# A graph-attention edge pass that keeps running sums by slot, and a tail that gathers two expert rows per node

## The edit

Three things. (1) TensorE multiplies each slot's one-hot matrix once with the three parts side by side (60 columns) in place of three times with 20; a bank holds eight slots (one side), and VectorE adds the three parts when it takes a side out into a room in SBUF. (2) The slot sums are no longer added to their buckets one by one: a scan runs through the 16 slots of a step, going on where a slot has the bucket of the slot before it, and after the last step the bucket sums are picked from the last slot of each bucket (25 copies, their columns read into registers two at a time). The columns are computed while the edges are sorted, ahead of this stage. (3) In the tail, three of the five groups get only their two chosen experts: GpSimd gathers the rows by an index made from the ranks (30 indirect DMAs), and VectorE makes two multiply-adds a tile and not four. With this the order within a step changes: messages, parts and one-hot matrices of a slot set are made at the start of its own step, and not in the step before; the scores of the next set are made after the first output copy, not before it.

```diff
-        y_d = dram("expert_outputs", [NE, P, NT * D])
+        y_d = dram("expert_outputs", [NE, P, KEPT * D])
...
-        gat_bkt = sb("gat_bkt", [1, ESTEPS * WORDS], i32)
+        gat_pick = sb("gat_pick", [1, PICKS], i32)
+        gat_same = sb("gat_same", [P, ESTEPS, STEP + 1])
...
-                step(V.tensor_copy(self.at_f[:, :, 0:STEP], self.table[0:1, 64:64 + GSLOTS].rearrange("p (n k) -> p n k", k=STEP)))
+                step(V.tensor_copy(self.bkt_f[:, :], self.table[:, 64:64 + GSLOTS]))
-                at = self.at_f[:, :, :].rearrange("p n (w k) -> p (n w) k", k=4)
-                for k in (2, 1, 0):
-                    step(V.scalar_tensor_tensor(at[:, :, k], at[:, :, k + 1], 32.0, at[:, :, k], ALU.mult, ALU.add))
-                V.tensor_copy(gat_bkt[:, :], at[:, :, 0])
+                V.tensor_tensor(self.same[:, 1:GSLOTS], self.bkt_f[:, 1:GSLOTS], self.bkt_f[:, 0:GSLOTS - 1], ALU.is_equal)
+                cols = self.col_i[:, :, :].rearrange("p n k -> p (n k)")
+                step(V.tensor_scalar(self.col_f[:, :], self.end[:, :], -1.0, 0.0, ALU.add, ALU.max))
+                V.tensor_copy(gat_same[:, :, 1:STEP + 1], self.same[:, :].rearrange("p (n k) -> p n k", k=STEP))
+                step(V.tensor_copy(cols[:, 0:NT], self.col_f[:, :]))
+                step(V.tensor_scalar(cols, cols, 4, None, ALU.logical_shift_right))
+                step(V.tensor_copy(self.col_g[:, :], cols[:, 0:NT]))
+                step(V.scalar_tensor_tensor(self.col_f[:, :], self.col_g[:, :], float(SEGW - STEP), self.end[:, :], ALU.mult, ALU.add))
+                V.tensor_scalar(self.col_g[:, :], self.fit[:, :], 0.5, None, ALU.is_gt)
+                step(V.tensor_scalar(self.col_f[:, :], self.col_f[:, :], float(SEGW), None, ALU.add))
+                step(V.tensor_tensor(self.col_f[:, :], self.col_f[:, :], self.col_g[:, :], ALU.mult))
+                step(V.tensor_copy(cols[:, 0:NT], self.col_f[:, :]))
+                step(V.tensor_scalar(self.col_i[:, :, 1], self.col_i[:, :, 1], 13, None, ALU.logical_shift_left))
+                V.tensor_tensor(gat_pick[:, :], self.col_i[0:1, :, 0], self.col_i[0:1, :, 1], ALU.bitwise_or)
                 dve.drain()
 
...
+                seg_room = t("gat_seg_room", [P, (ESTEPS + 1) * SEGW])
+                seg = seg_room[:, :].rearrange("p (n w k) -> p n w k", n=ESTEPS + 1, w=TW)
+                goes_on = t("gat_goes_on", [P, TW, STEP + 1])
...
-                    slot_sums = ps[:, 0:STEP * TW].rearrange("p (k w) -> p k w", w=TW)
+                    sides = (range(0, STEP // 2), range(STEP // 2, STEP))
+                    slot_parts = ps[:, 0:STEP // 2 * PARTS * TW].rearrange("p (k n) -> p k n", n=PARTS * TW)
...
-                        def reload(g):
-                            sp.dma_start(y_of[g], y_d[:, :, g * (GT * D):(g + 1) * (GT * D)].rearrange("e p n -> p e n")).then_inc(s_ym[g], 16)
-
                         sp.wait_ge(s_hot, ESTEPS)
                         sp.wait_ge(s_gd, ESTEPS)
-                        sp.wait_ge(s_mv, ESTEPS * PARTS)
-                        reload(0)
-                        sp.wait_ge(s_mm, ESTEPS + 1)
-                        reload(2)
-                        sp.wait_ge(s_a, STEPS * KF)
-                        reload(3)
-                        sp.wait_ge(s_mixed, GT)
-                        reload(1)
+                        sp.wait_ge(s_mv, ESTEPS * (PARTS + 1))
+                        sp.dma_start(y_0, y_d[:, :, 0:GT * D].rearrange("e p n -> p e n")).then_inc(s_y0, 16)
...
+                        pool.wait_ge(s_idx, 1)
+                        pool.wait_ge(s_mm, 2 * ESTEPS)
+                        pool.wait_ge(s_u, 16 * (NG - 1) * NE)
+                        for g in (2, 3, 1):
+                            if g == 3:
+                                pool.wait_ge(s_a, STEPS * KF)
+                            for j in range(2):
+                                for k in range(GT):
+                                    pool.indirect_dma_start(
+                                        out=pair_of[g][:, j, k * D:(k + 1) * D], out_offset=None,
+                                        in_=y_d.rearrange("e p (t d) -> (e p t) d", d=D),
+                                        in_offset=bass.IndirectOffsetOnAxis(ap=y_row[:, j, g * GT + k:g * GT + k + 1], axis=0)).then_inc(s_yg[g], 16)
...
-                                    if m == 1 and not (final and e >= ELAST - 2):
+                                    if m == 0 and not (final and e >= ELAST - 2):
                                         act.wait_ge(s_msg, n + 1)
                                         put(e, (n + 2) * STEP)
...
-                        def add_up(n, count):
-
-                            dve.wait_ge(s_mm, count)
-                            for w in range(WORDS):
-                                word = dve.value_load(gat_bkt[0:1, bass.ds(n * WORDS + w, 1)], min_val=0, max_val=(1 << 20) - 1)
-                                bkt = [word % 32, (word // 32) % 32, (word // 1024) % 32, word // 32768]
-                                for k in range(4 * w, min(4 * w + 4, STEP)):
-                                    b = nc.s_assert_within(bkt[k % 4], 0, NT - 1, skip_runtime_bounds_check_because="a slot's bucket is one of NT")
-                                    to = flat_sums[:, bass.ds(b * TW, TW)]
-                                    dve.drain()
-                                    last = V.tensor_tensor(to, to, slot_sums[:, k, :], ALU.add)
-                            last.then_inc(s_add, 1)
+                        run = lambda at: seg[:, bass.ds(at, 1), :, :].rearrange("p n w k -> p (n w) k")
+
+                        def take(n, side):
+
+                            dve.wait_ge(s_mm, 2 * n + side + 1)
+                            V.tensor_reduce(run(n + 1)[:, :, 1 + sides[side].start:1 + sides[side].stop],
+                                            slot_parts.rearrange("p k (q w) -> p w k q", q=PARTS), AX.X, ALU.add).then_inc(s_add, 1)
+
+                        def add_up(n):
+
+                            V.tensor_copy(goes_on[:, :, :], gat_same[:, bass.ds(n, 1), :].to_broadcast([P, TW, STEP + 1]))
+                            V.tensor_copy(run(n + 1)[:, :, 0], run(n)[:, :, STEP])
+                            dve.drain()
+                            flat = seg_room[:, bass.ds((n + 1) * SEGW, SEGW)]
+                            V.tensor_tensor_scan(flat, goes_on[:, :, :].rearrange("p w k -> p (w k)"), flat, 0.0, ALU.mult, ALU.add)
+                            dve.drain()
+
+                        def pick_sums():
+
+                            for c in range(PICKS):
+                                w = dve.value_load(gat_pick[0:1, c:c + 1], min_val=0, max_val=(1 << 26) - 1)
+                                at = [w % 8192, w // 8192]
+                                for k in range(min(2, NT - 2 * c)):
+                                    col = nc.s_assert_within(at[k], 0, ESTEPS * SEGW + STEP, skip_runtime_bounds_check_because="the last slot of a bucket, or none")
+                                    V.tensor_copy(sums[:, 2 * c + k, :], seg_room[:, bass.ds(col, TW, STEP + 1)])
+                            dve.drain()
 
...
+                        def moving(g, e, first=False):
                             n = g * NE + e
+                            messages(e, n)
                             if first:
                                 dve.sem_inc(s_add, 1)
                             else:
-                                add_up(n - 1, n + 1)
-                            if more:
-                                scores(e + 1, n + 1, g * 32 + 16 * ((e + 1) // 2 + 1))
-                            last_group = not ahead
-                            if not last_group:
+                                add_up(n - 1)
+                            for q in range(PARTS):
+                                split(q)
+                            one_hots(n)
+
+                        def edge_step(g, e, more, ahead, first=False):
+                            n = g * NE + e
+                            moving(g, e, first)
+                            if ahead:
                                 dve.wait_ge(s_free, n + 1)
                             for k in range(GT):
-                                copy_out(g, e, k, y_first[:, e, :] if last_group else yo[:, e % 2, :])
+                                copy_out(g, e, k, yo[:, e % 2, :] if ahead else y_first[:, e, :])
                                 if k == 0 and more:
-                                    one_hots(e + 1, n + 1)
+                                    scores(e + 1, n + 1, g * 32 + 16 * ((e + 1) // 2 + 1))
                                 if k == 1 and ahead:
-                                    dve.wait_ge(s_gd, n + 1)
-                                    lookups(e, n + 2, g * 32 + 16 * (e // 2 + 2))
-                                if k == 2 and more:
-                                    messages(e + 1, n + 1)
```

(94 more changed lines are left out.)

173 lines of the change are left out of this document (91 added, 82 removed).

## What the kernel has to compute

```python
e = jax.nn.leaky_relu(a_src[src] + a_dst[dst], negative_slope=0.2)
ee = jnp.exp(e - e_max[dst])
denom = jax.ops.segment_sum(ee, dst, num_segments=M)
msg = h[src] * (ee / (denom[dst] + 1e-16))[:, :, None]
agg = jax.ops.segment_sum(msg, dst, num_segments=M)      # M = 2048, 32768 edges
...
topk_s, topk_i = jax.lax.top_k(scores, 2)                # of 4 experts
w = jax.nn.softmax(topk_s, axis=-1)
for ei in range(4):
    g = jnp.where(topk_i == ei, w, 0.0).sum(-1)
    hh = jax.nn.gelu(x @ W1[ei] + b1[ei], approximate=False)
    out = out + g[..., None] * (hh @ W2[ei] + b2[ei])
```

## The kernel as it stood

| what | before |
|---|---|
| time, median of 3 runs (lowest to highest) | 2148.38 us (2145.76 to 2148.72) |
| the profiled execution: its time, its span | 2144.49 us, 2142.7 us |
| busy over the span: PE, DVE, ACT, POOL | 1678.4, 1148.7, 782.8, 1119.6 us |
| stage from 829 to 1215 us (GpSimd issues the 288 gathers): busy PE, DVE, POOL | 338.05, 191.08, 297.66 of 386.00 us |
| 1215 to 1247 us (the last steps with edges): busy PE, DVE | 31.79, 13.13 of 32.00 us |
| 1247 to 1290 us (two last experts, gates): busy PE, DVE | 37.68, 33.38 of 43.00 us |
| 1290 to 1357 us (tail: mixing, linear layer): busy PE, DVE, ACT | 40.09, 52.97, 35.19 of 67.00 us |

### Profiler output for the unedited kernel

The page is one execution under the profiler, slowest core; times in us unless marked ns, Lnnn a source line. Parts: engine busy times, 40 slices in busy tenths (PEclk is TensorE's granted clock), DMA queues, the critical chain, the costliest instruction groups (busy, mean ns, idle before and its releaser), DMA issues. The chain is left out here.

```text
span 2142.7 us, 29096 instructions
## 1 busy us (share of the span) xinstructions
PE 1678.4 (78%) x6406; PEld 1048.0 (49%) x6406; DVE 1148.7 (54%) x3398; ACT 782.8 (37%) x2168; POOL 1119.6 (52%) x1140
## 2 busy tenths in 40 slices
PE   0367777777779973899999996679999899945997
PEld 0145544444444462677777774334334343324776
DVE  6666655555544343455555469455555555573434
ACT  0069998888815272222222225200000000022221
POOL 1477777777740004777777500477777777720000
PEclk9789999999999955999999997765555655557999
DMA  4233333333320021222222632233333333311000
GB/s 140 57 104 105 105 105 104 105 104 105 105 61 2 1 90 45 53 52 73 54 70 57 57 142 75 86 106 105 105 105 105 105 105 104 105 29 45 25 12 23
DMA packets 88447, 168.01 MB, mean 78 GB/s; under 512 B 29907, under 2 KB 53188, under 8 KB 88388
## 3 DMA queue, kind: packets, MB, share of 16 engines
q0 software_dynamic: 49536, 113.12, 20.8%
q1 hardware_dynamic: 38852, 54.25, 7.5%
HBM read 146.31 MB, written 20.98 MB: 78 GB/s over the span
## 5 line engine op out<-in xcount | busy, mean ns | idle before, releaser
L778 POOL DMA_INDIRECT mp_rows<-rows_table,mp_idx x840 | 809.2, 963 | 427.6 <-issue 278.5
L827 PE MATMUL mp_ps<-mp_rows,mp_hot 128*128 128x257 f32 x1680 | 738.8, 544 | 220.6 <-DMA mp_rows<-rows_table,mp_idx 164.9
L827 PEld LDWEIGHTS mp_ps<-mp_rows,mp_hot 128*128 128x128 f32 x1680 | 340.5, 243 | 609.6 <-DMA mp_rows<-rows_table,mp_idx 403.8
L811 DVE TENSOR_TENSOR acc<-acc,mp_ps 128x257 f32 x840 | 355.2, 423 | 345.7 <-PE mp_ps L827 193.0
L1370 POOL DMA_INDIRECT gat_edge_room<-gat_src_table,gat_ix x288 | 297.7, 1034 | 111.4 <-issue 84.1
L797 DVE TENSOR_SCALAR mp_hot<-iota,mp_drel 128x128 f32<-128x128 f32 x864 | 211.4, 307 | 125.5 <-issue 122.7
L753 ACT COPY mp_drel<-slot_dst 128x3 f32 (+1 forms) x280 | 52.0, 186 | 541.0 <-PE mp_ps L827 453.6
L1766 PE MATMUL ex_ps<-ex_w,ex_hh 128*128 128x256 f32 x800 | 200.8, 396 | 26.1 <-DVE ex_yo L1514 25.9
L1751 PE MATMUL ex_ps<-acc,H 128*128 (+1 forms) x640 | 193.4, 447 | 1.4 <-ACT ex_hh L1399 1.3
L1766 PEld LDWEIGHTS ex_ps<-ex_w,ex_hh 128*128 128x128 f32 x800 | 147.2, 193 | 47.6 <-DVE ex_yo L1514 29.9
L685 PE MATMUL es_table<-es_cum,es_onehot 128*128 128x288 f32 x520 | 148.3, 408 | 0.0
(11 more groups left out here) (396 smaller groups left out, 1579.6 us busy)
## 6 DMA issues: line engine op xcount, KB each, us to landing
mp_rows<-rows_table,mp_idx POOLq DMA_INDIRECT x840, 2.7
expert_outputs<-ex_yo SPq DMA_DIRECT2D x16, 640.0 KB, 3.4
gat_edge_room<-gat_dst_rows SPq DMA_DIRECT2D x18, 512.0 KB, 3.7
gat_edge_room<-expert_outputs SPq DMA_DIRECT2D x3, 2560.0 KB, 8.9
gat_edge_room<-gat_src_table,gat_ix POOLq DMA_INDIRECT x288, 2.4
rows_table<-H SPq DMA_DIRECT2D x5, 640.0 KB, 3.9
rows_table<-ex_w SPq DMA_DIRECT2D x5, 640.0 KB, 3.3
X<-in_x SPq DMA_DIRECT2D x1, 3072.0 KB
```

The lines of the kernel that those rows point to most:

```text
L778: pool.indirect_dma_start(out=rows[:, k, 0:D], out_offset=None, in_=rows_d, in_offset=bass.IndirectOffsetOnAxis(ap=idx[:, k:k + 1], axis=0 ...
L811: last = nc.vector.tensor_tensor(to, to, ps[:, (u % 2) * UNIT + k, 0:RW], ALU.add)
L827: last = nc.tensor.matmul(ps[:, (u % 2) * UNIT + k, 0:RW], hot[:, u * UNIT + k, :], rows[:, u * UNIT + k, :], start=True, stop=True)
```

## Expected

The prediction took GpSimd's indirect DMAs to set the pace from 829 to 1215 us and VectorE the end from 1247 us. Its terms, -2.1 + 1.5 + 5.7 + 2.7 - 13.0 = -5.2 us, gave 2143.5 us, range 2133 to 2154.

## On the chip

About level: a run takes 0.18% less time than it did.

| | before | after |
|---|---|---|
| time, median of 12 runs each (lowest to highest) | 2146.14 us (2143.07 to 2148.84) | 2142.36 us (2139.53 to 2145.73) |
| ratio to before, 95% interval | | 0.9982 (0.9974 to 0.9989) |
| profiled execution, span | 2142.7 us | 2140.1 us |

The change is worth 3.8 us (2146.14 - 2142.36). The page's rows that answer to the earlier trace rows (line, operation, count | busy, mean ns | idle before) show the gathers as they were: 297.8 us busy with a mean of 1034 ns, as before.

What follows compares the result with a forecast made beforehand.

Steps and rivals of the forecast that it cites:

- GpSimd's gathers pace the edge pass: 829 to 1215 us: 288 indirect DMAs on GpSimd set the pace, 382 us; VectorE's 50.4 + 122.2 us of additions come off waiting.
- New holds on GpSimd by the scan and the added copies: Beside the gathers: added copies and the scan may hold GpSimd as the one-hot matrices do, in small; 1.5 us charged.
- The end of the edge pass: Stretch up to 1215 us: scores behind the first copy give back one output tile, about 2.1 us.
- The bucket sums: From 1247 us: side, scan (2.3 us) and 25 picked copies (about 13 us) replace additions of 9.6 us; 5.7 us more.
- Indices and shares: After 1247 us on VectorE: ranks, indices and shares add some ten short instructions, 2.7 us.
- The tail: Three groups lose two of four multiply-add rounds: six rounds of 2.07 us and their waits, 13 us less.
- The gathered rows: For the three groups: 30 gathers at about 1.3 us start some 16 us before first use, should be just in time.
- The two edge terms: In the edge pass: -2.1 us for one output tile and +1.5 us for holds on GpSimd by copies and scan.
- The case with the largest chance: Whole kernel: faster than the kernel before, chance 0.47.
- the case within 0.2%: Whole kernel: time within 0.2% of the kernel before, chance 0.32.

## Review

### Why the prediction was right, and where two of its terms were not

The main cause of the outcome: in the tail (from the last output copy of the experts to the last result of the linear layer) three of five groups of tiles mix two experts' rows and not four, and that ends 8.1 us earlier than it did (66.5 us before, 58.4 after the change). Alone on the kernel before it took the time from 2144.52 to 2139.75 us (ratio 0.9973, 0.9964 to 0.9983). The measured gain of the whole change is 3.8 us of 2146.14. It is not larger because the sums are now picked with 13 register loads in the place where VectorE sets the pace (12.0 us, 6.0 more from copy to copy), and because ranks, indices and shares take 2.35 us more. These two eat the 4.0 us that the last edge steps gave and part of the tail's.

- The forecast was 2143.5 us from 2148.38, 4.9 less, in a range of 2133 to 2154; it came out at 2142.36 from 2146.14, 3.8 less. The terms of the forecast add up to -5.2 us, which gives 2143.2 and not the 2143.5 that was written. The start was a median of three runs, 2.2 us above that of twelve, so the closeness of the two times is partly luck.
- The claim that GpSimd's gathers pace the edge pass, so that freeing VectorE and TensorE of most of the slot sums is worth nothing there: right. They were 297.7 us of busy time before and 297.8 after, the last one starts at 1214.05 and 1214.37 us, and GpSimd never stands longer than 0.31 us between two of them. Two runs only moved instructions of VectorE about, with all its work unchanged. With the next scores put back ahead of the first output copy, in the changed kernel, the gathers took 304.4 us, and the kernel was 9.4 us slower than the change by the ratios. With scores and one-hot matrices made later, in the kernel before, they took 311.4 us, and the kernel was 10.0 us slower than the one before. Kernels with the same order of the edge pass differ among themselves by up to 2.5 us of gathers (297.8, 298.1 and 300.3). What holds GpSimd in this stretch is what the stretch costs.
- New holds on GpSimd by the scan and the added copies, forecast at +1.5 us: the mechanism was right and its net effect was luck. In the changed kernel 13 gathers beside the scan are longer by 3.1 us in all, and 15 beside the taking out of the sides by 2.1. But the one-hot matrices, at their new place, lengthen gathers by 19.2 us where it was 22.1, and 1.6 us beside a subtraction and 1.1 beside a multiplication of the messages are gone. With some smaller shifts that is +0.1 us in all.
- The end of the edge pass, forecast at -2.1 us for one output tile: mis-sized. It gave 4.0 us. The tile is there: when the last scores are done TensorE is at its fourth tile and not at its third. With the scores put back ahead of the first copy the way from the last gather to the last edge copy was 31.3 us and not 29.3 (28.9 and 29.7 in two other kernels with the order of the change). It needs the one-hot matrices out of the way too: with the scores moved alone in the kernel before, 2.28 us of them stood in the same wait and the time stayed (ratio 1.0001). The two thirds of the slot matmuls that went were called worthless, and behind the last gather they are not: TensorE sets the pace there, and the five tiles of the last edge step took 9.25 us in place of 10.2. That difference was read from the traces and not tried by itself.
- The bucket sums, forecast at 5.7 us more: right in size, 6.0, though its parts missed both ways. The picks took 12.0 us and not 13, the last side and scan 3.15 and not 2.3. The forecast took the 9.6 us of the last 16 additions for a cost that goes. They were hidden: with the loads left out, TensorE set this stretch at 10.4 us, where the kernel before had 10.8. The difference came out only because the additions took about as long as TensorE did. With the loads left out the kernel ran at 0.9951 of the kernel before, 6.6 us less than the whole change.
- Indices and shares, forecast at 2.7 us: 2.35.
- The tail, forecast at -13.0 us: mis-sized, 8.1. The multiply-adds are gone as forecast (six rounds of 2.07 us, 12.4 us). The step that failed is the overlap: the rounds had also been what VectorE did while it waited for the linear layer of the group before. In the three groups 1.79, 1.27 and 2.49 us of waits appeared, ahead of the statistics with which the next group's chain starts. With the statistics moved ahead of those waits the kernel took 2136.86 us beside 2144.52, by the two ratios 4.1 us less than the change (the intervals, 0.9950 to 0.9976 and 0.9974 to 0.9989, just overlap), and its tail took 52.4 us in place of 58.4. Not all of this is the order. In the first of the three groups TensorE's granted clock was 1.00 in that run and 0.85 in the change. The run with the loads left out had 1.00 there too, in the old order, and also none of the waits. So about 2.3 of the 6.0 us may belong to the clock, and the order's own share stays open.
- The gathered rows were in time: the first ten start from 1275.48 to 1287.17 us, VectorE needs them at 1292.31, and no wait for them is seen.

The two edge terms together (-0.6 us, where -4.0 came) were 3.4 us too small and the tail 4.9 us too large, so the total is closer than its parts: the two misses cancelled in good part, which is luck. The case with the largest chance, faster by over 0.2%, was just missed by the median (ratio 0.9982, 0.9974 to 0.9989); the outcome lies in the case within 0.2%, which had 0.32.

### What to carry to other kernels

When work is taken off an engine that sets the pace, look at what it was waiting for behind that work: of 12.4 us of multiply-adds removed 8.1 came through, and with the next instructions in another order the kernel took 4 us less again. A loop of tiny instructions whose addresses come from registers costs its loads (0.60 us for each word here, 0.17 for a copy), so put it where the engine waits anyway: the old additions, register loads and all, had cost at most 0.4 us there (10.8 us from copy to copy, 10.4 with neither additions nor loads), because they ran beside TensorE's hidden layer. And beside an engine that paces a stretch, the place of another engine's instructions matters even where that engine has plenty of idle time.

### What the runs showed of the hardware

VectorE's instructions lengthen the indirect DMAs that GpSimd issues, and how much depends on where they fall, not only on how long they are. The usual gather takes 0.94 us. In the changed kernel the 17 gathers beside the one-hot matrices (2.28 us) take 1.89 to 3.04 us, 13 beside the scan (0.87 us) take 0.99 to 1.40, and 15 beside the taking out of a side (0.65 us) 1.02 to 1.25. The same VectorE work gave 297.7, 297.4 and 311.4 us of gathers in three orders of the kernel before, 297.8 and 304.4 in two of the changed one. Gather by gather, the dear orders are those in which short instructions meet more gathers: a subtraction of 0.49 us met 30 and not 14 in the one, a comparison of 0.75 us 18 and not 3 in the other. These counts are read from the times at which the instructions lie beside each other.
The Trainium skill (SBUF — State Buffer, section "SBUF: two separate sides") says that VectorE and GpSimd share one pair of SBUF ports as a lock: an instruction of GpSimd, or one of VectorE in certain modes or with two SBUF inputs, holds it for its whole length, whichever starts first. The Trainium skill says in the same section that GpSimd cannot write the descriptors of its DMAs while certain copies of VectorE run. The traces agree in kind: the 2.58 us gather, begun 0.51 us after the one-hot matrices, ends 0.81 us after them. No run tells the ports from another cause.
The scan over 340 elements takes 0.87 us, the copy of as many 0.34. The Trainium skill (DVE: opcode table, instruction layouts, handler registers and perf-mode slots, section 6, Datapath and trigger behaviour) has the built-in scan run at half throughput; the trace agrees in kind, with a larger ratio, 2.6, though a copy is not the same work.
In the tail TensorE's granted clock differed from kernel to kernel, and VectorE's waits with it: the first group with two rounds took 11.8 us at a granted clock of 0.85, with 1.79 us of waits, and 9.8 us at 1.00, with none, for the same instructions.
